# Spline graph convolution on one core: five of fourteen tiles fetched by one-hot matmuls, double row buffers, two product groups

## The diff under test

A body now fetches five tiles by one-hot matmuls and gathers nine. The row buffer `xg` and the lane-shifted sources `src_p` are doubled; from the second body pair on the shift is done on ScalarE. The product groups are two of seven tiles instead of four of 4, 4, 3 and 3. A pick buffer is three PSUM banks wide instead of two. VectorE makes three fifths of a body's one-hots two bodies ahead and the other two fifths one body ahead; it loads its `acc` columns seven at a time. GpSimd waits for the products of two bodies back, and the indices are placed when the gathers of their slot have landed.

```diff
...
-    SIZES = [4, 4, 3, 3]
+    SIZES = [7, 7]
...
-    R = 4
+    R = 5
...
+    AHEAD = 3
+    SLOT = 16
+    HALF_SLOT = SLOT // 2
...
-        base_row = sb("base_row", [1, T], i32)
+        base_row = sb("base_row", [1, BODIES, SLOT], i32)
...
-        xg = sb("xg", [E, BT, C])
+        xg = sb("xg", [E, 2, BT, C])
...
-        src_p = sb("src_p", [P, R * E], fp16)
+        src_p = sb("src_p", [P, 2, R * E], fp16)
...
-        ps_p = [bank[:, 2 * i:2 * i + 2].rearrange("p b (h c) -> p (b h) c", h=2) for i in range(2)]
-        ps_e = [bank[:, 4 + g] for g in range(G)]
+        ps_p = [bank[:, 3 * i:3 * i + 3].rearrange("p b (h c) -> p (b h) c", h=2)[:, 0:R] for i in range(2)]
+        ps_e = [bank[:, 6 + g] for g in range(G)]
...
-            sp.dma_start(base_row[:], base_dram.rearrange("(o t) -> o t", o=1)).then_inc(s_base_r, 16)
+            for g in range(G):
+                bases = base_dram.rearrange("(o b t) -> o b t", o=1, t=BT)[:, :, START[g]:START[g] + SIZES[g]]
+                sp.dma_start(base_row[:, :, g * HALF_SLOT:g * HALF_SLOT + SIZES[g]], bases).then_inc(s_base_r, 16)
...
-                        pool.wait_ge(s_mm[g], j * 2 + (l * BODIES + b + 1))
+                        if first and l == 0:
+                            pool.wait_ge(s_mm[g], 1)
+                        else:
+                            pool.wait_ge(s_mm[g], j * 2 + (l * BODIES + b))
                         pool.sem_inc(s_go, 1)
                         for t in range(START[g], START[g] + DMA_TILES[g]):
-                            pool.indirect_dma_start(xg[:, t, :], None, table,
+                            pool.indirect_dma_start(xg[:, b, t, :], None, table,
                                                     bass.IndirectOffsetOnAxis(idx[:, b, t:t + 1], 0),
-                                                    ).then_inc(s_gather[g], 16)
...
+            def next_indices(b, i, l, body):
+
+                for g in range(G):
+                    act.wait_ge(s_gather[b][g], i * (16 * DMA_TILES[g]) + 16 * DMA_TILES[g] * (l * PAIRS + 1))
+                place_indices(b, body)
+
+            def sources_by_lane(b, i, l):
+
+                act.wait_ge(s_src_b[b], i * 16 + 16 * (l * PAIRS + 2))
+                act.wait_ge(s_pick, i * (2 * FIFTHS) + (l * BODIES + b + 1) * FIFTHS)
+                nc.scalar.activation(src_p[:, b], src_b[:, b], ACT.Identity, bias=lane[:]).then_inc(s_lane, 1)
...
-                act.wait_ge(s_mm[G - 1], body + 1)
-                nc.scalar.copy(xg[:, DT:BT], ps_p[slot][:, :, 0:C]).then_inc(s_kept, 1)
+                act.wait_ge(s_mm[G - 1], body)
+                nc.scalar.copy(xg[:, slot, DT:BT], ps_p[slot][:, :, 0:C]).then_inc(s_kept, 1)
...
-
-                        act.wait_ge(s_mm[LAST_DMA], j * 2 + (l * BODIES + b + 2))
-                        place_indices(b, j * 2 + (b + 2))
+                        sources_by_lane(b, j, l)
+                        next_indices(b, j, l, j * 2 + (b + 2))
                         keep_picked(1 - b, j * 2 + (l * BODIES + b + 1))
...
-                def run_body(i, b, pick_next=True, products_first=False):
+                def run_body(i, b, pick_next=True):
 
                     body = i * 2 + (l * BODIES + b)
-                    for g in range(G):
-                        if products_first:
-                            multiply(g, i, b)
-                        if pick_next:
-                            if g == 0:
-                                pe.wait_ge(s_picked, body + 1)
-                            pick_fifth(1 - b, body + 1, g)
-                        if not products_first:
-                            multiply(g, i, b)
+                    multiply(0, i, b)
                     if pick_next:
-                        pick_fifth(1 - b, body + 1, G)
+                        pe.wait_ge(s_picked, body + 1)
+                        for q in range(AHEAD):
+                            pick_fifth(1 - b, body + 1, q)
+                    multiply(1, i, b)
+                    if pick_next:
+                        for q in range(AHEAD, FIFTHS):
+                            pick_fifth(1 - b, body + 1, q)
...
-                run_body(0, 0, products_first=True)
+                run_body(0, 0)
...
+            def pick_block(slot, j):
+                return nc.vector.tensor_scalar(pick[:, j, :], src_p[:, slot], float(P * j - MID), None, ALU.is_equal)
...
-            dve.wait_ge(s_lane, 1)
+            for b in range(2):
+                dve.wait_ge(s_src_b[b], 16)
+                sources_by_lane(b)
+            dve.wait_ge(s_lane, 2)
             dve.wait_ge(s_tr, TABLES)
-            make_fifth(0)
+            make_fifth(0, 0)
...
-                    base_row[0:1, bass.ds(tile, BT)], engines=DVE_ONLY, min_val=0,
-                    max_val=NODES - 1, skip_runtime_bounds_check_because="a destination is a node")
-
-                def add_tile(g, u):
+                def load_bases(g):
+
+                    _, at = nc.values_load_multi_w_load_instructions(
+                        base_row[0:1, bass.ds(i * 2 + b, 1), g * HALF_SLOT:g * HALF_SLOT + SIZES[g]].rearrange(
+                            "o b t -> o (b t)"), engines=DVE_ONLY, min_val=0,
+                        max_val=NODES - 1, skip_runtime_bounds_check_because="a destination is a node")
+                    return at
...
-
+                def pick_for_next(q, at):
+
+                    if at == 0:
+                        dve.wait_ge(s_used, body * FIFTHS + (q + 1))
+                    last = pick_block(1 - b, q * NQ + at)
+                    if at == NQ - 1:
+                        last.then_inc(s_pick, 1)
+
+                def pick_for_second(q, at):
+
+                    if at == 0:
+                        dve.wait_ge(s_used, body * FIFTHS + (FIFTHS + q + 1))
+                        if q == 0:
+                            dve.wait_ge(s_lane, body + 3)
+                    last = pick_block(b, q * NQ + at)
+                    if at == NQ - 1:
+                        last.then_inc(s_pick, 1)
...
+                bases = load_bases(0)
                 dve.wait_ge(s_kept, body + 1)
-                rows = xg[:, DT:BT]
+                rows = xg[:, b, DT:BT]
                 nc.vector.tensor_tensor(rows, rows, ps_p[b][:, :, C:2 * C], ALU.add).then_inc(s_mid, 1)
-                if next_pick:
-                    dve.wait_ge(s_src_b[b], i * 16 + 16 * (l * PAIRS + 1) + 16)
-                    dve.wait_ge(s_pick, body * FIFTHS + 2 * FIFTHS)
-                    sources_by_lane(b)
+                late = [(q, j) for q in range(AHEAD, FIFTHS) for j in range(NQ)] if finish_pick else []
+                soon = [(q, j) for q in range(AHEAD) for j in range(NQ)] if next_pick else []
+                if late:
+                    pick_for_next(*late[0])
                 dve.wait_ge(s_mid, body + 1)
                 nc.vector.tensor_tensor(rows, rows, ps_p[b][:, :, 2 * C:3 * C], ALU.add).then_inc(s_picked, 1)
-                for g in range(G):
-                    if next_pick:
-                        dve.wait_ge(s_used, body * FIFTHS + (FIFTHS + g + 1))
-                        if g == 0:
-                            dve.wait_ge(s_lane, body + 3)
-                    dve.wait_ge(s_mm[g], body + 2)
-                    for u in range(NQ):
-                        if u < SIZES[g]:
-                            add_tile(g, u)
-                        if next_pick:
-                            last = pick_block(g * NQ + u)
-                    if next_pick:
-                        last.then_inc(s_pick, 1)
-                    if next_rhs:
-                        if g == 0:
-                            if first:
-                                finish_basis()
-                            dve.wait_ge(s_rhs[G - 1], body + 1)
-                            make_hot(tile + BT)
-                            dve.wait_ge(s_hot, body + 2)
-                        make_rhs(g, tile + BT)
-                if next_pick:
-                    dve.wait_ge(s_used, body * FIFTHS + 2 * FIFTHS)
-                    make_fifth(G)
+                dve.wait_ge(s_mm[0], body + 2)
+                for u in range(SIZES[0]):
+                    add_tile(0, u, bases)
+                    if late:
+                        pick_for_next(*late[u + 1])
+                for at in late[SIZES[0] + 1:]:
+                    pick_for_next(*at)
+                if next_rhs:
+                    products(0)
+                for at in soon[0:2 * NQ]:
+                    pick_for_second(*at)
+                bases = load_bases(1)
+                dve.wait_ge(s_mm[1], body + 2)
+                for u in range(SIZES[1]):
+                    add_tile(1, u, bases)
+                    if soon and u < NQ:
+                        pick_for_second(*soon[2 * NQ + u])
+                if next_rhs:
+                    products(1)
 
             for l in range(2):
                 if l == 1:
                     dve.wait_ge(s_hi, len(CHUNKS) + 1)
```

(112 more changed lines are left out.)

## What the kernel has to compute

```python
def spline_conv(x, src, dst, pseudo, W, root, bias, n_nodes):
    b0 = _quad_basis(pseudo[:, 0])      # 3 values of each edge
    b1 = _quad_basis(pseudo[:, 1])
    B = (b0[:, :, None] * b1[:, None, :]).reshape(pseudo.shape[0], 9)
    x_src = x[src]
    msg = B[:, 0:1] * (x_src @ W[0])
    for k in range(1, 9):
        msg = msg + B[:, k:k + 1] * (x_src @ W[k])
    out = jax.ops.segment_sum(msg, dst, num_segments=n_nodes)
    return out + x @ root + bias

h = relu(spline_conv(x, ..., W1, root1, b1, 3125))
h = relu(spline_conv(h, ..., W2, root2, b2, 3125))
return layernorm(x + h)
```

## Baseline

| | before |
|---|---|
| median of three runs | 1570.79 us (1566.55 to 1572.03) |
| span of the profiled execution | 1566.3 us |
| PE busy | 1345.1 us (86%) |
| DVE busy | 1199.6 us (77%) |
| POOL busy | 1141.8 us (73%) |
| ACT busy | 116.5 us (7%) |
| mean granted TensorE clock | 0.958 of full speed |
| chain that ended last | POOL 35%, PE 33%, issue 20%, DMA 10% |
| VectorE busy from 100 to 400 us | 235.19 us |

### One profiled run, no edit

How to read it: one execution, slowest core, us unless ns; L and a number is a source line. 1 busy time by engine, 2 the same in 40 slices (tenths; PEclk the granted TensorE clock), 3 DMA queues, 4 the chain that set the end, 5 groups by cost and what they waited for, 6 DMA issues and landing times.

```text
span 1566.3 us, 50271 instructions
## 1 busy us (share of the span) xinstructions
PE 1345.1 (86%) x17728; PEld 1200.4 (77%) x17728; DVE 1199.6 (77%) x5372; ACT 116.5 (7%) x303; POOL 1141.8 (73%) x1145
## 2 busy tenths in 40 slices
PE   3889888898888888989798898988888898889977
PEld 3778788787788787878468787877878787888862
DVE  8978787878787877878568787778787878777853
ACT  5200000000000000000120000000000000000002
POOL 8677777777777777777457777777777777777761
PEclk9999999999999998999899999999999999999988
DMA  3111121212111111111011111111121211111110
GB/s 94 25 36 36 35 39 33 38 32 39 36 35 36 36 35 36 35 36 35 17 40 37 35 36 35 36 35 37 34 39 32 39 33 38 36 35 36 32 24 21
DMA packets 61987, 56.01 MB, mean 36 GB/s; under 512 B 29647, under 2 KB 43647, under 8 KB 61863
## 3 DMA queue, kind: packets, MB, share of 16 engines
q0 software_dynamic: 35840, 36.77, 14.3%
q1 hardware_dynamic: 26120, 18.87, 4.2%
HBM read 53.77 MB, written 1.80 MB: 35 GB/s over the span
## 4 chain that ended last, share of the span: by engine, by line
POOL 35%; PE 33%; issue 20%; DMA 10%; DVE 1%; ACT 1%; POOLq 0%; DVEq 0%; SPq 0%
POOL xg L326 34%; PE bank L540 22%; PE bank L559 7%; DMA xg<-h_dram,idx 6%; DMA xg<-in_x_dram,idx 4%; PE bank L609 4%; DVE stage L638 1%; PE bank L488 0%; POOL basis L291 0%; PE bank L526 0%; DMA stage<-in_src_dram 0%; ACT stage L381 0%; POOLq L337 0%; DVE acc L780 0%; ACT stage L379 0%
## 5 line engine op out<-in xcount | busy, mean ns | idle before, releaser
L540 PE MATMUL bank<-parts,stage 125*128 125x192 bf16 x11200 | 1039.0, 252 | 3.4 <-issue 2.3
L540 PEld LDWEIGHTS bank<-parts,stage 125*128 125x128 bf16 x11200 | 933.1, 100 | 27.2 <-issue 2.4
L669 DVE TENSOR_SCALAR stage<-src_p 125x512 bf16<-125x512 f16 x2800 | 765.6, 307 | 1.8 <-PE bank L540 1.6
L326 POOL DMA_INDIRECT xg<-in_x_dram,idx x560 | 558.0, 996 | 182.3 <-issue 169.3
L326 POOL DMA_INDIRECT xg<-h_dram,idx x560 | 546.2, 975 | 174.8 <-issue 158.5
L780 DVE TENSOR_TENSOR acc<-acc,bank 128x40 f32 x1568 | 304.6, 194 | 176.6 <-PE bank L559 162.7
L559 PE MATMUL bank<-rhs,xg 128*64 128x40 f32 (+1 forms) x6272 | 279.7, 233 | 182.4 <-DMA xg<-in_x_dram,idx 93.2
L559 PEld LDWEIGHTS bank<-rhs,xg 128*64 128x64 f32 x6272 | 231.7, 143 | 260.7 <-issue 231.9
L687 DVE TENSOR_TENSOR rhs<-basis,hot 128x288 f32<-128x288 f32 x448 | 185.8, 415 | 16.3 <-DVE hot L680 12.0
L785 DVE TENSOR_TENSOR xg<-xg,bank 128x256 f32<-128x256 f32 x112 | 47.2, 421 | 112.3 <-issue 111.7
L387 ACT CAST idx<-srcT 128x10 int32 (+1 forms) x112 | 22.3, 200 | 926.6 <-PE bank L559 911.3
(11 more groups left out here) (74 smaller groups left out, 156.1 us busy)
## 6 DMA issues: line engine op xcount, KB each, us to landing
src_b<-src_dram SPq DMA_DIRECT2D x112, 125.0 KB
xg<-in_x_dram,idx POOLq DMA_INDIRECT x560
xg<-h_dram,idx POOLq DMA_INDIRECT x560
x_rows<-in_x_dram SPq DMA_DIRECT2D x1, 781.2 KB
stage<-in_edge_attr_dram SPq DMA_DIRECT2D x1, 768.0 KB
h_dram<-h_rows SPq DMA_DIRECT2D x6, 125.0 KB
out_dram<-h_rows SPq DMA_DIRECT2D x6, 125.0 KB
stage<-in_src_dram SPq DMA_DIRECT2D x1, 384.0 KB
```

The costliest lines, as they stand in the source:

```text
L326: pool.indirect_dma_start(xg[:, t, :], None, table, bass.IndirectOffsetOnAxis(idx[:, b, t:t + 1], 0),).then_inc(s_gather[g], 16)
L540: last = nc.tensor.matmul(ps_p[slot][:, r, 0:3 * C], pick[:, j, r * E:(r + 1) * E], parts[:, j].rearrange("p n c -> p (n c)"),  start=(j = ...
L669: return nc.vector.tensor_scalar(pick[:, j, :], src_p[:], float(P * j - MID), None, ALU.is_equal)
```

## Expected

GpSimd's gather issue bounds the loop before, TensorE after: about 12.55 us a body, 0.2 less, saving 21 to 25 us over 112 bodies, with first bodies costing 2 to 4 us more. Forecast 1548 us, range 1520 to 1580.

## Measured

New time over old: 0.9722, so faster.

The changed kernel takes 1525.75 us (median; 1525.34 to 1526.95), against 1569.64 us for the kernel before (1566.55 to 1572.03) in the same comparison: ratio 0.9722, 95% interval 0.9708 to 0.9736, 43.9 us faster. The forecast was 1548 us, with a range of 1520 to 1580. The side and the range hold; the saving is about twice the forecast one.

A forecast was written before the change was run, and what follows sets the result against it.

The forecast's parts named there:

- GpSimd as the limit before and TensorE as the limit after: In the loop, GpSimd's gather issue paces bodies before; with nine gathers it needs 11.4 us and TensorE limits at 12.5 us.
- the difference between the two limits: Per loop body, from 12.74 us before to about 12.55 us after, stated as 0.2 us less.
- GpSimd before, 12.74 us: Loop before: 157 gathers, 152.8 us plus 46.0 us of issue gaps, 1.27 us each; 15.7 bodies in 200 us.
- TensorE after, 12.47 us, rounded to 12.5: TensorE's work per changed body: 10.80 us before, plus 2.12 for picks, less some 0.45; stated as 12.5 us.
- The 25 more picks: TensorE's added picks per body, at 0.085 us each, add 2.12 us.
- 0.45 us back for fewer switches: On TensorE, two fewer alternations between products and picks per body give back some 0.45 us, an estimate.
- Bubbles between TensorE and VectorE: Small bubbles in each loop body, with VectorE kept beside TensorE; body about 12.55 us against TensorE's 12.5.
- VectorE close behind: VectorE per body: 10.0 us busy, plus 0.9 one-hots and 0.2 additions, less 0.4 shift; with idle, 11.7 us.
- 2 to 4 us more at the start of each layer: The wider first body of each layer costs 2 to 4 us more.
- The double buffer as what lets GpSimd run ahead: In the loop, the doubled row buffer lets GpSimd run ahead, so its wait leaves the path; no separate size given.
- TensorE's waits for rows before the change: TensorE's 26.4 us of waits, about 1.7 us a body: the single row buffer makes issue, landing and products partly serial.
- The named danger: TensorE-VectorE handshakes leaving 0.6 us of bubbles a body, or a lower TensorE clock: 13.0 us, 1600 us; slower given 0.18.

## Review

### Why the prediction named the right limits and half the saving

**The main cause of the 43.9 us is the gather that left each body.** GpSimd issued gathers 1.28 us apart, and ten of them were the 12.82 us of a body; with nine it no longer sets the time, and TensorE's 12.40 us do. Shown from three sides. Leaving one gather out of each body of the old kernel took it from 1569 to 1438.7 us. The changed kernel with ten gathers and four picked tiles again took 1565.3 us. And leaving one more gather out of the changed kernel brought nothing: 1529.8 us against 1525.75.

**The two product groups are, by an estimate, what left room for the gain.** TensorE's work in a body of the kernel before was 10.80 us, and 25 more picks at 0.082 us each are 2.05. With half as many runs of picks and of products, which gives back some 0.45 us, that makes the 12.40 us that were measured; with four groups it would be 12.85, and nothing would be saved. No run separates this: with ten gathers the two groups brought nothing to a steady body (12.83 us against 12.82), because GpSimd set the time.

**GpSimd as the limit before and TensorE as the limit after: right.** The prediction had GpSimd's issuing of gathers pace the loop and TensorE take over once a gather was gone. The runs above show both.

**The step that failed is the difference between the two limits, forecast at 0.19 us a body (12.74 - 12.55) and measured at 0.42 (12.82 - 12.40).** Three terms of it were off, all in the same direction:

- *GpSimd before, 12.74 us.* The prediction counted only the 46.0 us of its idle time that the profile calls issue. All of it makes 1.28 us a gather and not 1.27 (152.8 + 47.8 us for 157), and forty bodies took 12.82 us each: 0.08 us.
- *TensorE after, 12.47 us, rounded to 12.5.* The changed kernel needs 12.40: 0.07 us. The 25 more picks were priced at 3.40 / 40 = 0.085 us each, which holds the fixed part of a run of picks. In the trace before, 40 picks in a row held TensorE for 3.40 us and 20 for 1.76, so one more pick costs (3.40 - 1.76) / 20 = 0.082 us, 2.05 us for 25 instead of 2.12. The other term, 0.45 us back for fewer switches, was right: the products fell from 2.12 to 1.88 us, and two runs of picks fewer give 0.24 us.
- *Bubbles between TensorE and VectorE, with that rounding 0.08 us.* There are none: TensorE is busy for 300.00 of 300 us.

Together that is 0.23 us a body, 26 us over 112 bodies. The Trainium skill, TensorE: Matmul & The Clock Gate, section "Wait — 56ns, not 53.3ns?", gives columns / 2.4 GHz plus about 2.5 ns from the start of one matmul to the next at the full clock. By that, an estimate, 192 columns take 82.5 ns; the trace, with 82 ns, agrees.

**VectorE close behind: too high.** It was put at 11.7 us a body, though the terms given add up to 11.6. It is busy for 248.25 / 24.2 = 10.3 us and idles for 1.6 us waiting for the picked rows, so it has slack. The wider one-hot blocks were to add 0.9 us a body; their busy time rose from 765.6 to 825.1 us in the whole kernel, 0.5 us a body.

**2 to 4 us more at the start of each layer: right.** The first products start at 48.59 us instead of 45.85 in the first layer, 2.7 us later, and in the second 14.97 us after TensorE starts its last work of the first layer instead of 12.91, 2.1 us later.

The stated 1548 us lies below the prediction's own terms: 112 x 0.19 = 21 us less in the loops and at least 2 us more at the starts make about 1552 from its 1570.79. That the forecast saving of 22 us came out closer to 43.9 than this sum is luck. When two limits lie 0.42 us apart in 12.8, an error of 0.23 us halves the answer.

**The double buffer as what lets GpSimd run ahead: wrong as a needed part.** With one row buffer the changed kernel took 1530.97 us, and its steady body stayed at 12.40 us; the second buffer is worth 5 us of 44. The prediction had also read TensorE's waits for rows before the change (26.4 us in 200) as a cost of the single buffer. They were GpSimd's rate seen from TensorE: with double buffers and ten gathers TensorE still waited 31.4 us in 200.

**The named danger, 13.0 us a body and 1600 us by handshakes or a lower clock, did not come.** The clock went the other way: 0.958 mean before, 0.991 after.

### What to carry to other kernels

When one engine's issue rate sets the time, moving one unit of its work to the next engine pays the difference between the two engines' times per body, not the unit's own cost: a gather was worth 1.17 us a body alone and 0.42 us once TensorE had its 25 extra picks, even with fewer switches between picks and products. So both limits must be known to well under their difference, which asks for marginal prices, taken from a long and a short run of the same instruction. A wait of one engine for another's rows tells who is late, not that a buffer is missing; count the late engine's rate first.

### What the runs showed of the hardware

TensorE lost clock by being made to wait. In the kernel before, it waited 2.42 us for gathered rows, until 441.38 us, and the stretches behind show its granted clock falling to half about 1.2 us after it had resumed (columns: stretch and its length in us, PE, PEld, DVE, ACT, POOL busy with their counts, granted clock, DMA share, GB/s):

```profile
439.00:440.00 1.00, 0.00 (x0) 0.00 (x0) 0.94 (x6) 0.00 (x0) 0.89 (x1) 1.00 0.67 86
440.00:441.00 1.00, 0.00 (x0) 0.00 (x0) 0.46 (x1) 0.00 (x0) 0.69 (x2) 1.00 0.34 79
441.00:442.00 1.00, 0.62 (x17) 0.61 (x18) 0.00 (x0) 0.00 (x0) 0.69 (x2) 1.00 0.05 10
442.00:443.00 1.00, 1.00 (x12) 0.98 (x11) 0.66 (x4) 0.00 (x0) 0.69 (x2) 0.78 0.17 33
443.00:444.00 1.00, 1.00 (x9) 0.94 (x8) 1.00 (x7) 0.00 (x0) 0.89 (x1) 0.50 0.15 33
```

The 20 picks that began at 441.97 us took 2.87 us instead of 1.82, at 1.2 instead of 2.4 GHz for most of their time. The Trainium skill, TensorE: Matmul & The Clock Gate, section "Part 1: The HAM clock gate", has the lower clock as the default that activity releases. The trace agrees with a fall after idling, but not after each wait: the 2.58 us that TensorE waited until 415.88 us were followed by a granted clock of 1.00 up to 424 us. The mean clock in the loops was 0.94 to 0.95 in the changed kernel with ten gathers, 0.96 to 0.97 before, 1.00 where no wait was left. It cost no visible time while gathers set the pace: with ten gathers the changed kernel's clock was below that of the kernel before and it was 4 us faster.

From 400 to 600 us the issue spacing of a gather held at 1.28 us in every kernel that GpSimd paced, with ten and with nine gathers a body, while VectorE's one-hots were 512 columns wide.
